# Two more gathers fetched row by row, on ScalarE's queue between two of its copies

### What is the reference?

```python
emb = tables[jnp.arange(N_FEAT)[None, :], inputs]        # 2048 x 26 x 64, tables 26 x 12500 x 64
flat = emb.reshape(B, N_FEAT * EMBED)
lz = flat @ lin_w + lin_b                                # 2048 x 256
delta = jnp.einsum('bfe,of->boe', emb, inner_w)
lp = jnp.sqrt(jnp.sum(delta * delta, axis=-1))           # 2048 x 256
prod_out = jnp.concatenate([lz, lp], axis=1)
h = jax.nn.relu(prod_out @ w1 + b1)
return jax.nn.sigmoid(h @ w2 + b2)                       # 2048 x 1
```

### Which lines change?

Five gathers are fetched row by row in place of three. SyncE keeps three (tiles 4, 7 and 12 in place of 4, 8 and 12). ScalarE takes two, those of tiles 8 and 15: in each of the tiles 1 to 7 it sends a part of the rows for tile 8, and in each of the tiles 8 to 14 a part of those for tile 15. A part is 19 rows (14 in the last of the seven), in groups of 8, and stands right behind the copy of block 0. GpSimd issues 411 gathers in place of 413.

```diff
-    LENT = (4, 8, 12)
+    SP_LENT = (4, 7, 12)
+    ACT_LENT = {8: range(1, 8), 15: range(8, 15)}
+    LENT = SP_LENT + tuple(ACT_LENT)
     AHEAD = 8
...
+        def lend(eng, t, parts):
+            i = LENT.index(t)
+            for first in range(0, len(parts), AHEAD):
+                group = parts[first:first + AHEAD]
+                rows = [eng.value_load(idx_row[p:p + 1, t, LENT_H, LENT_C:LENT_C + 1]) for p in group]
+                for p, row in zip(group, rows):
+                    eng.dma_start(lent[i][p:p + 1, LENT_H, :],
+                                  table_rows[bass.ds(row, 1), :]).then_inc(lent_loaded[i], 16)
...
             sp.wait_ge(rows_ready, 2)
-            for i, t in enumerate(LENT):
-                for p0 in range(0, P, AHEAD):
-                    rows = [sp.value_load(idx_row[p:p + 1, t, LENT_H, LENT_C:LENT_C + 1])
-                            for p in range(p0, p0 + AHEAD)]
-                    for p, row in enumerate(rows, p0):
-                        sp.dma_start(lent[i][p:p + 1, LENT_H, :],
-                                     table_rows[bass.ds(row, 1), :]).then_inc(lent_loaded[i], 16)
+            for t in SP_LENT:
+                lend(sp, t, range(P))
...
                 for k in range(0, NB, 2):
                     act.wait_ge(tile_turned, t * NB + k + 1)
                     keep_turned(nc.scalar.copy, s, k).then_inc(xt_kept[0], 1)
+                    for u, during in ACT_LENT.items():
+                        if k == 0 and t in during:
+                            part = -(-P // len(during))
+                            first = (t - during[0]) * part
+                            act.wait_ge(rows_ready, 2)
+                            lend(act, u, range(first, min(first + part, P)))
```

### Where does the old version spend its time?

How to read it: one execution, slowest core, us unless ns; L and a number is a source line. 1 busy time by engine, 2 the same in 40 slices (tenths; PEclk the granted TensorE clock), 3 DMA queues, 4 the chain that set the end, 5 groups by cost and what they waited for, 6 DMA issues and landing times.

```text
span 540.7 us, 10740 instructions
## 1 busy us (share of the span) xinstructions
PE 358.4 (66%) x3654; PEld 311.2 (58%) x3654; DVE 178.5 (33%) x630; ACT 171.2 (32%) x580; POOL 391.0 (72%) x421
## 2 busy tenths in 40 slices
PE   1798777774746758397574958747396675629646
PEld 0597666663635648286463847646385564628535
DVE  3501516161612316151140614305061241605224
ACT  1201625151513305061241514215161341505124
POOL 6777777777777777777777777777777777777730
PEclk9999978785865756557685585768558675855878
DMA  8222222222221222222222222222212222121210
GB/s 164 26 29 27 29 28 28 29 28 28 28 27 29 28 29 27 28 28 29 27 29 28 27 26 28 28 27 29 27 27 27 28 28 26 28 27 29 28 15 2
DMA packets 20840, 16.36 MB, mean 30 GB/s; under 512 B 12514, under 2 KB 14178, under 8 KB 20786
## 3 DMA queue, kind: packets, MB, share of 16 engines
q0 software_dynamic: 13216, 13.56, 19.6%
q1 hardware_dynamic: 6912, 2.05, 1.9%
q10 hardware_dynamic: 658, 0.07, 0.1%
HBM read 15.64 MB, written 0.01 MB: 29 GB/s over the span
## 4 chain that ended last, share of the span: by engine, by line
POOL 71%; issue 23%; DVE 2%; PE 2%; DMA 1%; POOLq 0%; ACT 0%; DVEq 0%
POOL emb L204 71%; DVE pairs L334 1%; PE sums L307 1%; POOL lent L204 1%; DMA emb<-in_L_rec_tables_dram,idx_row 0%; DMA idx_raw<-in_r_inputs_dram 0%; PE head L269 0%; PE turned L260 0%; POOLq L69 0%; PE gram L295 0%; PE head L313 0%; DVE square L446 0%; ACT lp L376 0%; PE sums L318 0%; DVE xt L324 0%
## 5 line engine op out<-in xcount | busy, mean ns | idle before, releaser
L204 POOL DMA_INDIRECT emb<-in_L_rec_tables_dram,idx_row x410 | 387.2, 944 | 126.8 <-issue 124.7
L334 ACT COPY pairs<-gram 26x56 f32<-26x56 f32 (+1 forms) x512 | 122.7, 240 | 65.2 <-PE gram L295 58.2
L334 DVE COPY pairs<-gram 26x56 f32<-26x56 f32 (+1 forms) x512 | 127.7, 249 | 38.0 <-PE gram L295 29.8
L295 PE MATMUL gram<-xt 64*128 64x104 f32 x1024 | 102.5, 367 | 31.9 <-DVE pairs L334 24.0
L260 PE MATMUL turned<-ident,emb 128*128 128x128 f32 x205 | 52.3, 391 | 105.8 <-DMA emb<-in_L_rec_tables_dram,idx_row 90.6
L295 PEld LDWEIGHTS gram<-xt 64*128 64x128 f32 x1024 | 92.6, 269 | 42.2 <-ACT pairs L334 30.3
L269 PE MATMUL head<-xt,fold 64*32 64x64 f32 x1664 | 101.1, 287 | 0.0
L260 PEld LDWEIGHTS turned<-ident,emb 128*128 128x128 f32 x205 | 32.1, 191 | 115.9 <-DMA emb<-in_L_rec_tables_dram,idx_row 101.8
L269 PEld LDWEIGHTS head<-xt,fold 64*32 64x32 f32 x1664 | 89.3, 146 | 13.5 <-issue 13.5
L324 ACT COPY xt<-turned 128x512 f32<-128x512 f32 x32 | 32.7, 1021 | 189.2 <-PE turned L260 189.2
L324 DVE COPY xt<-turned 128x512 f32<-128x512 f32 (+1 forms) x32 | 22.2, 695 | 207.9 <-PE turned L260 207.9
(11 more groups left out here) (39 smaller groups left out, 50.1 us busy)
## 6 DMA issues: line engine op xcount, KB each, us to landing
emb<-in_L_rec_tables_dram,idx_row POOLq DMA_INDIRECT x410
lent<-in_L_rec_tables_dram SPq DMA_DIRECT2D x384, 0.2 KB
lin_sb<-in_L_rec_lin_w_dram SPq DMA_DIRECT2D x1, 1664.0 KB, 8.8
idx_raw<-in_r_inputs_dram SPq DMA_DIRECT2D x4, 48.8 KB, 7.3
w_sb<-in_L_rec_w_dram ACTq DMA_DIRECT2D x1, 64.0 KB
lent<-in_L_rec_tables_dram,idx_row POOLq DMA_INDIRECT x3
inner_sb<-in_L_rec_inner_w_dram SPq DMA_DIRECT2D x1, 26.0 KB, 2.6
idx_raw<-in_r_inputs_dram SPq DMA_DIRECT2D x1, 6.5 KB, 2.1
```

The lines of the kernel that those rows point to most:

```text
L204: nc.gpsimd.indirect_dma_start(dst, None, table_rows, bass.IndirectOffsetOnAxis(ap=idx_row[:, t, h, c:c + 1], axis=0)).then_inc(gathered[s ...
L295: last = nc.tensor.matmul(gram[n % GRAMS][:, h, g * K:(g + 1) * K], xt[s][rows, b0:b0 + QUAD, :].rearrange("p b f -> p (b f)"), xt[s][rows ...
L334: last = copy(dst[:, :, first:first + STEP_B - j:QUAD, :], src[j * SLOTS:j * SLOTS + F, :, :, j, l * Q:l * Q + nf])
```

### How long did it take before?

| | |
|---|---|
| median time of 3 runs | 544.3 us (543.01 to 544.51) |
| profiled execution, its own time | 542.46 us |
| its span | 540.7 us |
| busy: PE, DVE, ACT, POOL | 358.4, 178.5, 171.2, 391.0 us |
| mean granted TensorE clock | 0.718 of full speed |

### What did the forecast say?

ScalarE with TensorE become the bound: tile 15's first copy at 561.7, then 5.2 and 20.6 us to a span end of 587.5; 591 with 3.6 us added, some 3 us off, gives 588 us, 8 in 10 within 560 to 608.

### Faster or slower?

The kernel now needs 6.9% more time.

The changed kernel takes 580.95 us (median of 5 runs, 580.63 to 582.39) against 543.96 us before: a ratio of 1.0685, 95% interval 1.0667 to 1.0704, so 37 us more. The profiled execution has a span of 580.6 us against 540.7; the mean granted clock of TensorE is 0.714 of full speed (0.718 before).

A forecast was written before the change was run, and what follows sets the result against it.

The forecast's parts named there:

- the rows of a tile take longer than the gap in which they are issued: Between ScalarE's copies of blocks 0 and 2: 19 rows last 14.3 us and overrun the 10.8 us gap by 3.4.
- The delay is handed on from tile to tile: From block-2 copy to next block-0 copy, a serial 20.0 us chain: lending tile 35.3 us against 32.4, GpSimd's lead used up.
- The sum: From tile 1's first copy at 75.0, fourteen tiles of 35.3 us less twice 3.8 us give tile 15's at 561.7.
- The term mis-sized: Rows on ScalarE behind the block-0 copy: 19 rows at SyncE's 0.75 us each, 14.3 us, added to the copy's 1.0.
- Two further terms of 3 us: At the end of the sum: 3.6 us added for timed median above span, some 3 us off for shorter early-tile steps.
- What a row is made of: In SyncE's row stream: 0.75 us a row, the DMA instruction showing only 225 ns and the rest being index load.
- What the change could win: On GpSimd's chain of gathers 1.25 us apart: two gathers fewer take 2.5 us off, all the change can win.
- The strongest way to the other side: On ScalarE: a row under 0.55 us, 19 fit the gap, only two gathers count, 541.8 us; faster given 0.09.

### Why was the prediction right?

The prediction said that 19 rows on ScalarE's queue, between its copies of the first and the third block, would overrun the gap there, that ScalarE and TensorE would then set the end in place of GpSimd, and that the time would be 588 us (560 to 608). It measured 580.95 us, 37 us above the kernel before.

- **The main cause: the rows of a tile take longer than the gap in which they are issued.** In the changed kernel the copy of the third block starts 13.7 to 14.2 us after that of the first has ended, where in the kernel before about 10.8 us were free (9.4 to 12.3 from tile 3 on), and everything behind it in the tile waits. A tile with 19 rows then lasts 34.8 us in the mean, longer than the 32.4 us of its gathers, so ScalarE and TensorE set the pace. Shown by moving only 5 of each 19 rows to another idle stretch of ScalarE: the same 256 rows then cost nothing, and the kernel took 543.19 us, a ratio of 0.9974 (0.9963 to 0.9985) to the kernel before.
- **Not the DMAs' traffic.** With the same number of row DMAs at the same places, but one index load a part in place of 19, so that from tile 4 on they ended inside the gap, and with GpSimd issuing 413 gathers as before, the kernel took 544.59 us, ratio 1.0000 (0.9987 to 1.0014).
- **The delay is handed on from tile to tile, and GpSimd's lead hides it at first.** This step held. The prediction had a lending tile at 35.3 us against the 32.4 us of 26 gathers; it took 34.8 in the mean. GpSimd, which had waited for no turn, waited 22.8 us in eight tiles, from tile 7 on. With rows in the first seven lending tiles alone the kernel took 3.2 us more than before, with those in the last seven alone 5.6 us, but both together 37, so a fixed price of a row is ruled out: the lending in the second half takes away the time in which the first half's delay of 35 us would be caught up (tiles without rows repeated every 23.9 us).
- **The sum was 7 us too high at the last tile's first copy** (561.7 forecast, 554.85 in the trace). Of that, 4.9 us come from the gaps filled with rows (192.7 forecast, 187.8 measured) and 3.1 from the rest of the tile (20.0 us forecast, 19.8 measured, fourteen times); the first lending tile began 0.8 us later than assumed. The term mis-sized is the part: the prediction added 14.3 us of rows (0.75 us each) behind the copy's 1.0 us, 15.3 together. But the index loads start together with the copy, so its 1.0 us is hidden, and 19 rows then last 15.0 us in the mean from the copy's start, 0.79 us each: a full group of eight takes 0.76 a row, the last group of three 0.88.
- **Two further terms of 3 us cancelled each other, which is luck.** The prediction added 3.6 us because the median of the kernel before lay that far above the span of its one profiled execution; the median of the changed kernel lies 0.4 us above its own. And it took 3 us off for shorter steps in the early tiles, without a row that shows it; in the trace the tiles 1 to 6 and 8 to 13 repeat every 34.8 and 34.9 us in the mean.
- **What a row is made of was wrong.** The prediction took the DMA for 225 ns and called the other 0.5 us index load. The DMAs of a group start 0.39 us apart, as between two of them stand two register instructions of 37 and 29 ns and short gaps, and the loads cost 0.35 us each: the duration in the record is not the distance between issues. The total, 0.75 us a row as SyncE showed it, was nearly right (0.79), and the sum used only that.
- **What the change could win was half of what was said.** The prediction put the two dropped gathers at 2.5 us. With the rows placed so that they cost nothing, 1.2 us were won. In the trace of the kernel before, the end hangs on the 24th gather of the last tile, and the turn that needs the 26th waits for no DMA; so of the two dropped gathers only that of tile 8, 1.25 us, lay on the path. That is a reading of the trace, in agreement with the 1.2 us, and was not isolated by a run.
- **The strongest way to the other side**, rows cheap enough to fit the gap, did not happen, since a row cost ScalarE 0.79 us and SyncE 0.75. Where 5 of the 19 rows went to another gap, the 14 that were left did fit, by another means. By the Trainium skill ("Trainium Kernel Development and Optimization", Key Constraints), DMAs issued from several engines run on the same DMA engines, and issuing from more of them saves only the sequencer's issue time. The runs agree: what mattered was which sequencer spent the time and when, 13.7 to 14.2 us of it in a gap of about 10.8, and not the DMAs, which alone left the ratio at 1.0000.

### What carries over to other kernels?

Work on an engine's queue is free as long as it fits the gap in which it stands: measure the gap from the end of one instruction to the start of the next in the timeline, price the work by its distance from issue to issue in another queue of the same kernel and not by the duration of its records, and split it over several gaps if it is longer. An overrun in a serial chain counts in every tile once the tile becomes longer than the pace of the engine that sets the end (here 34.8 us against 32.4; at 30.8 it cost nothing), and a buffer's lead hides it at first, so a half of such a change, tried alone, says little about the whole. And a gather dropped from the engine that sets the end is worth its time only if something later in that engine's stream is waited for; that is read from the trace here, and no run isolated it.

### What did the runs show of the hardware?

- ScalarE's queue issues ahead of its own datapath: the index loads began together with a copy of 1.02 us (both at 75.8 us), and where only one load stood ahead of them, the row DMAs began 0.66 us after the copy's start, before its end. The next copy waited for all of them (13.8 us in tile 1).
- A row DMA with a register address has a record of about 0.23 us, but the next one starts 0.39 us later, with two register instructions (37 and 29 ns) in between; where all 19 used one row number, 19 of them took 6.4 us, 0.34 each.
- One index load alone lasted 0.46 to 0.48 us; in a group of eight a load cost 0.35.
